# A second product from 16-bit halves, a first chunk transposed on TensorE, and three moves in the order of the work

## The diff under test

The second product of the application takes a high and a low 16-bit half of the hidden layer and of the transposed `w1`: ScalarE writes the high halves, VectorE the low ones, and 48 matmuls of 256 columns stand where 16 float32 products stood. The final `w1` is transposed through the banks `Y` in place of `Z`. The router of phase 1 lags by three chunks in place of two, and the first choice of experts in phase 1 moves behind chunk 6 in one piece. In phase 0 the first chunk is normalised on VectorE, transposed on TensorE and split from PSUM, without a DMA transpose; the rows of chunk 1 go out ahead of those of chunk 0, all loads of `x` are issued ahead of the second expert's weights, and the splits of that expert move from shared tile 4 to 6. `choice_weights` moves behind `slot_rows` in both phases. In the first attention chunk the projections of keys and values are issued ahead of the last shared product, and the gate dots ahead of its eviction.

```diff
@@ sync @@
             load_weights(0)
-            load_x(1)
-            load_x(2)
-            load_weights(1)
-            load_x(3)
-            front_out(0, 0)
-            for M in range(4, NM):
+            for M in range(1, NM):
                 load_x(M)
-            load_weights(2)
...
-            for M in range(1, NM):
+            for M in (1, 0, 2, 3, 4, 5, 6, 7):
                 front_out(0, M)
-                if M == 6:
-                    load_weights(3)
+                if M == 0:
+                    load_weights(1)
+                elif M == 3:
+                    load_weights(2)
+            load_weights(3)
@@ tensor @@
+            pe.wait_ge(dve_xn.sem, dve_xn.at(0))
+            for c in range(DC):
+                for j in range(NT):
+                    last = pe.transpose(P[4 + c][:, j * 128:(j + 1) * 128], xnf(0)[:, j, c * 128:(c + 1) * 128], ident)
+                last.then_inc(x0_ps.sem, 1)
             router(0, 0)
...
-            drain()
-
             def project_kv(c, j, dst):
...
             for j in range(NT):
                 project_kv(0, j, PA[j])
+            drain()
...
             def y_apply(a):
-                pe.wait_ge(zq_h.sem, zq_h.at(a))
-                if a > 0:
+                if a == 0:
+                    pe.wait_ge(wq_l.sem, wq_l.at(0))
+                else:
                     pe.wait_ge(pq_ok.sem, pq_ok.at(a - 1))
+                pe.wait_ge(hq_l.sem, hq_l.at(a))
                 for b in range(2):
                     for j in (2 * b, 2 * b + 1):
                         tok = slice(j * 128, (j + 1) * 128)
                         last = products(Y[b][:, (j % 2) * D:(j % 2 + 1) * D],
-                                        [(hTq(a)[:, k, tok], w1q[:, k, :]) for k in range(IC)])
+                                        [(hq(a)[:, i, k, tok], w1q[:, l, k, :]) for k in range(IC)
+                                         for i, l in ((0, 0), (1, 0), (0, 1))])
...
-                if M >= 2:
-                    router(1, M - 2)
+                if M >= 3:
+                    router(1, M - 3)
                 y_apply(M)
...
                 if u == 0:
+                    router(1, NM - 3)
                     router(1, NM - 2)
                     positions(2)
@@ scalar @@
-            front_high(0, 0)
-            split_weights(0)
-            front_high(0, 1)
-            split_weights(1)
+            split_weights(0)
+            for c in range(DC):
+                act.wait_ge(x0_ps.sem, x0_ps.at(0, c + 1))
+                copy(fx(0)[:, :, 0, c, :], P[4 + c][:, :].rearrange("p (j t) -> p j t", j=NT)).then_inc(x0_h.sem, 1)
+            front_high(0, 1)
+            front_high(0, 0)
             for u in range(2 * BEFORE[0]):
                 hidden(u)
                 if u + 2 < NM:
                     front_high(0, u + 2)
+                elif u == 6:
+                    split_weights(1)
...
                     silu(hTq(a)[:, k, :], Z[k][:, :], 1.0 / (SK * SW)).then_inc(zq_h.sem, 1)
+                    if k % 2 == 1:
+                        act.wait_ge(zq_h.sem, zq_h.at(a, k + 1))
+                        to = slice(k - 1, k + 1)
+                        copy(hq(a)[:, 0, to, :], hTq(a)[:, to, :], SH).then_inc(hq_h.sem, 1)
@@ vector @@
             front_norm(0, 0)
+            dve.wait_ge(ln_sc.sem, ln_sc.at(0))
+            for j in range(NT):
+                dve.tensor_scalar(xnf(0)[:, j, :], x[:, 0, j, :], f_rs[0][:, j:j + 1], f_nb[0][:, j:j + 1],
+                                  ALU.mult, ALU.add).then_inc(dve_xn.sem, 1)
             front_norm(0, 1)
...
+            split_weights(0)
+            for c in range(DC):
+                dve.wait_ge(x0_h.sem, x0_h.at(0, c + 1))
+                last = dve.tensor_tensor(fx(0)[:, :, 1, c, :], P[4 + c][:, :].rearrange("p (j t) -> p j t", j=NT),
+                                         fx(0)[:, :, 0, c, :], ALU.subtract)
+            last.then_inc(fx_ld[0].sem, 16)
...
-                if u == 4:
+                if u == 6:
                     split_weights(1)
...
-            choice_weights(0)
             place_experts(0)
...
             slot_rows(0)
+            choice_weights(0)
...
+            gate_dots(0)
             drain()
-            gate_dots(0)
             k_done(0)
...
+            def hidden_low(a):
+                for b in range(2):
+                    to = slice(2 * b, 2 * b + 2)
+                    dve.wait_ge(hq_h.sem, hq_h.at(a, b + 1))
+                    low(hq(a)[:, 1, to, :], hTq(a)[:, to, :], hq(a)[:, 0, to, :], SH).then_inc(hq_l.sem, 1)
...
+            hidden_low(0)
+            hidden_low(1)
             for M in range(NM):
                 add_memory(M)
                 front_norm(1, M)
-                if NB < M <= NB + 2:
-                    choose(1, 0, M - NB - 1)
+                if M + 2 < NM:
+                    hidden_low(M + 2)
                 if M < NM - 1:
                     front_low(1, M)
+                if M == NM - 2:
+                    choose(1, 0, 0)
+                    choose(1, 0, 1)
...
-                    choice_weights(1)
                     place_experts(1)
...
                     slot_rows(1)
+                    choice_weights(1)
```

More of the change, by code:

```diff
@@ L204, in row_of, with turn @@
             return half(dyn[:, at:at + 2048]).rearrange("p (q a i) -> p q a i", a=128, i=2)
+        def turn(f):
+            return 1 - f if f < 2 else f
         gel = dyn[:, 14336:15360].rearrange("p (c t) -> p c t", c=IC)
@@ L268, in macaron_kernel, with dots_g @@
         skv = dyn[:, 12288:14336].rearrange("p (j i) -> p j i", j=NT)
-        dots_g = dyn[:, 14336:17408].rearrange("p (j d) -> p j d", j=12)
+        def dots_g(c):
+            at = 0 if c == 0 else 14336
+            return dyn[:, at:at + 3072].rearrange("p (j d) -> p j d", j=12)
         def m_w1(c):
@@ L287, in macaron_kernel @@
         w0s = half(dyn[:, 15360:16384]).rearrange("p (l c i) -> p l c i", l=2, c=DC)
-        w1q = dyn[:, 16384:17408].rearrange("p (c d) -> p c d", c=IC)
+        w1q = half(dyn[:, 16384:17408]).rearrange("p (l c d) -> p l c d", l=2, c=IC)
         prq = tiles4(ov_lo[:, 4096:5120])
@@ L292, in hTq, with hq @@
             return ov_lo[:, (a % 2) * 2048:(a % 2 + 1) * 2048].rearrange("p (c t) -> p c t", c=IC)
+        def hq(a):
+            at = (8192, 12288)[a % 2]
+            return half(dyn[:, at:at + 2048]).rearrange("p (l c t) -> p l c t", l=2, c=IC)
         at_sm = [0]
@@ L324, in macaron_kernel @@
         spill = ev("weights_spilled", 2 * NU * 16)
-        reload_a, reload_b, reload_c = (ev("shared_expert_reloaded", 32), ev("experts_reloaded", 32),
-                                        ev("experts_567_lo_reloaded", 16))
+        reload_a, reload_b = ev("shared_expert_reloaded", 32), ev("experts_reloaded", 48)
         zdum = ev("dummy_rows_zeroed", 16)
         pool_c, dve_c = ev("pool_constants", 5), ev("dve_constants", 6)
-        rw_h, rw_l = ev("router_hi"), ev("router_lo")
-        sb2_h, sb2_l = ev("sb2_hi"), ev("sb2_lo")
+        small_h, small_l = ev("router_then_bias_hi", 2), ev("router_then_bias_lo", 2)
         w_hi, w_lo = ev("weights_hi", 2), ev("weights_lo", 2)
@@ L339, in macaron_kernel @@
         lg_ps = ev("logits_in_psum", NB)
+        x0_ps, x0_h = ev("first_front_in_psum", DC), ev("first_front_hi", DC)
         rt, wt_ok = ev("router_steps", 23), ev("choice_weights", 3)
@@ L360, in macaron_kernel @@
         m_up = ev("memory_updated", 5)
-        w0h, w0l = ev("w0_hi"), ev("w0_lo")
+        w0h, wq_l = ev("w0_hi"), ev("final_memory_lo", 3)
         s_st, s_mv, s_rs, s_xn = (ev("attn_stats", NT), ev("attn_mean_var", NT), ev("attn_rstd_steps", 2),
@@ L391, in macaron_kernel @@
         zq_ps, zq_h = ev("zT_apply_in_psum", IC), ev("hT_apply", IC)
+        hq_h, hq_l = ev("hT_apply_hi", 2), ev("hT_apply_lo", 2)
         yq_ps, yq_ri = ev("y_apply_in_psum", 2), ev("y_apply_rms_steps", 2)
@@ L426, in front_out @@
                 s = fx_slot(n, M)
-                sp.wait_ge(xl_ok.sem, xl_ok.at(f))
+                sp.wait_ge(xl_ok.sem, xl_ok.at(turn(f)))
                 if n == 0 and M >= 6:
@@ L432, in front_out @@
                     sp.wait_ge(mm1_ps.sem, mm1_ps.at(LAST0))
-                sp.dma_start_transpose(fx(s).rearrange("p j l c t -> p (j l c) t"),
-                                       xhl(f).rearrange("p j l d -> p (j l d)")).then_inc(fx_ld[f % 4].sem, 16)
+                if f > 0:
+                    sp.dma_start_transpose(fx(s).rearrange("p j l c t -> p (j l c) t"),
+                                           xhl(f).rearrange("p j l d -> p (j l d)")).then_inc(fx_ld[f % 4].sem, 16)
                 row = M * 4 * 128 + (1 if M >= NM // 2 else 0)
@@ L559, in _ @@
                 sp.wait_ge(fx_ld[2 + i].sem, fx_ld[2 + i].at(3))
-            sp.dma_start(ov_lo[:, lo_567], sp_lo[:, lo_567]).then_inc(reload_c.sem, 16)
+            sp.dma_start(ov_lo[:, lo_567], sp_lo[:, lo_567]).then_inc(reload_b.sem, 16)
```

(72 more changed lines are left out.)

## The computation

```python
# x: (8, 512, 256) float32
x = x + 0.5 * moe(layernorm(x))              # 256 -> 512 -> 256, gelu; softmax router, top 2 of 8, plus shared expert
xn = layernorm(x)
k, v = rmsnorm(silu(xn @ wk.T), k_norm), silu(xn @ wv.T)        # in 8 chunks of 64 tokens per row of the batch
for chunk in range(8):                        # scan: one clipped gradient step with momentum on w0, w1, ln
    pred = k_c + rmsnorm(silu(k_c @ w0.T) @ w1.T, ln)
    w0, w1, ln = update(grad(mean((v_c - pred)**2 * theta_c)), eta_c, beta_c)
q = rmsnorm(silu(xn @ wq.T), q_norm)
x = x + q + rmsnorm(silu(q @ w0.T) @ w1.T, ln)                  # memory application, final w0, w1, ln
x = x + 0.5 * moe(layernorm(x))
```

## Baseline

| what | value |
|---|---|
| time, median of 3 (lowest, highest) | 1235.16 us (1233.1, 1235.8) |
| the profiled execution: time, span | 1235.46 us, 1233.4 us |
| mean granted TensorE clock | 0.965 |
| busy: TensorE, weight load, VectorE, ScalarE, GpSimd | 90%, 68%, 60%, 54%, 36% |
| chain that ended last, by engine | PE 70%, DVE 13%, ACT 5%, POOL 4%, DMA 4%, issue 3% |
| TensorE busy in 0 to 45 us, 45 to 105 us | 22.42 us, 51.69 us |
| TensorE busy in 105 to 130 us | 4.52 us |
| TensorE busy in 830 to 914 us (application) | 75.75 us |

### Its profile

One profiled execution on the slowest core, in us unless ns is written; L12 is line 12 of the kernel. 1 busy time (PEld: TensorE's weight loads), 2 busy tenths in 40 slices (PEclk: granted clock), 3 DMA queues, 4 the chain that ended last, 5 costly groups with the idle time before them and its releaser, 6 DMA issues.

```text
span 1233.4 us, 23538 instructions
## 1 busy us (share of the span) xinstructions
PE 1114.5 (90%) x7788; PEld 842.3 (68%) x7788; DVE 744.5 (60%) x1670; ACT 666.8 (54%) x1470; POOL 443.8 (36%) x505
## 2 busy tenths in 40 slices
PE   3993799999978999999999998799988899999996
PEld 2773588888865564555645545366667788888885
DVE  5689343333355878888887795515459433334458
ACT  6883255555544555756657566345545355555552
POOL 4200577777510212122121220111220477777510
PEclk9997799999998999999999999899989899999998
DMA  9672998897521120101201100326537566767557
GB/s 306 135 223 71 205 208 219 220 222 187 115 98 48 52 69 18 52 18 51 69 18 52 29 7 18 71 84 142 98 74 302 112 146 151 150 152 151 120 196 240
DMA packets 191682, 151.03 MB, mean 122 GB/s; under 512 B 155857, under 2 KB 164178, under 8 KB 190802
## 3 DMA queue, kind: packets, MB, share of 16 engines
q1 hardware_dynamic: 176306, 108.16, 34.2%
q0 software_dynamic: 14976, 40.91, 12.4%
q10 hardware_dynamic: 288, 0.46, 0.1%
HBM read 65.61 MB, written 46.66 MB: 91 GB/s over the span
## 4 chain that ended last, share of the span: by engine, by line
PE 70%; DVE 13%; ACT 5%; POOL 4%; DMA 4%; issue 3%; SPq 1%; DVEq 0%; POOLq 0%; ACTq 0%
PE ps L699 17%; PE ps L772 7%; PE ps L774 7%; PE ps L773 7%; PE ps L791 7%; PE ps L792 7%; PE ps L793 6%; PE ps L922 4%; PE ps L955 4%; PE ps L981 3%; DMA dyn<-dyn 2%; DVE dyn L1354 1%; DVE dyn L1531 1%; DVE ov_lo L1864 1%; DVE x L1594 1%
## 5 line engine op out<-in xcount | busy, mean ns | idle before, releaser
L1354 DVE SCALAR_TENSOR_TENSOR dyn<-dyn 128x512 f16<-128x512 f32 (+1 forms) x228 | 160.2, 710 | 279.2 <-ACT dyn L1061 278.9
L1112 ACT ACTIVATE dyn<-ps,cst 128x256 f32<-128x256 f32 x440 | 182.4, 465 | 266.8 <-PE ps L774 256.8
L772 PE MATMUL ps<-dyn,ov_hi 128*128 128x256 f16 x880 | 245.8, 279 | 15.6 <-DMA dyn<-dyn 15.6
L791 PE MATMUL ps<-ov_hi,dyn 128*128 (+1 forms) x880 | 241.1, 274 | 8.3 <-DVE dyn L1354 8.3
L773 PE MATMUL ps<-dyn,ov_hi 128*128 128x256 f16 x880 | 245.8, 279 | 0.0
L774 PE MATMUL ps<-dyn,ov_lo 128*128 128x256 f16 x880 | 245.7, 279 | 0.0
L792 PE MATMUL ps<-ov_hi,dyn 128*128 (+1 forms) x880 | 241.0, 274 | 0.0
L793 PE MATMUL ps<-ov_lo,dyn 128*128 (+1 forms) x880 | 240.9, 274 | 0.0
L612 POOL DMA_INDIRECT dyn<-xd,token x156 | 158.1, 1013 | 161.4 <-DVE token L1557 110.2
L620 POOL DMA_INDIRECT yt<-dyn,dest x156 | 156.2, 1001 | 86.2 <-DVE dyn L1419 44.1
L1061 ACT ACTIVATE dyn<-dyn 128x512 f16<-128x512 f32 (+1 forms) x235 | 154.4, 657 | 25.7 <-DVE dyn L1678 7.0
(11 more groups left out here) (226 smaller groups left out, 1739.0 us busy)
## 6 DMA issues: line engine op xcount, KB each, us to landing
dyn<-yt SPq DMA_DIRECT2D x32, 512.0 KB, 4.6
dyn<-w_experts SPq DMA_DIRECT2D x10, 512.0 KB, 5.1
spill_hi<-ov_hi SPq DMA_DIRECT2D x9, 512.0 KB
spill_lo<-ov_lo SPq DMA_DIRECT2D x9, 512.0 KB
x<-x_in SPq DMA_DIRECT2D x8, 512.0 KB, 6.7
b<-w_experts SPq DMA_DIRECT2D x8, 512.0 KB, 6.0
xd<-dyn SPq DMA_DIRECT2D x8, 512.0 KB, 4.3
qd<-b SPq DMA_DIRECT2D x8, 512.0 KB, 2.7
```

The source lines that it names most:

```text
L772: pe.matmul(dst, we_hi[:, w], moving(0, c), start=c == 0, stop=False)
L791: pe.matmul(dst, hh(u)[:, k, tok], we_hi[:, w], start=k == 0, stop=False)
L1112: act.activation(gel[:, k, :], P[(u % 2) * 2 + g][:, (k % 2) * TR:(k % 2 + 1) * TR], ACT.Gelu, scale=1.0 / (SX * SW), bias=cst[:, bass.ds( ...
L1354: return dve.scalar_tensor_tensor(dst, src, scale, hi, ALU.mult, ALU.subtract)
```

## Measured

New time over old: 1.0088, so slower.

The changed kernel takes 1245.59 us (median of 4, 1244.67 to 1247.55) against 1235.47 us: a ratio of 1.0088, 95% interval 1.0071 to 1.0106. It is slower by about 10 us, outside the range that was given.

The account below looks back on a forecast made before the run. Steady application chunks were taken as bound by two loops of 12.75 us, TensorE's and one beside it. The terms, application end 3.5, start -2, choice weights -2, first attention chunk +1, were summed to no change: 1235.5 us, range 1228 to 1243.

Parts of the forecast that it names:

- the steady chunks of the application: Application of the memory: two equally long loops, one on TensorE, one beside it, were said to give rounds of 12.75 us.
- The loop through VectorE, GpSimd and ScalarE: Steady application chunks: squares, RMS, add, norm, scale and normalisation, without waiting for TensorE, were to stay at 12.75 us.
- The choice of experts now stands behind the last low half: End of the application: last router and second product wait, so that product ends 3 to 4 us later, net of gains.
- A gain of 2.5 us: Application, chunk before the last: 2.5 us saved because the choice of experts leaves that chunk.
- A gain once, about 2 us at the first chunk: Application, first chunk: the 16-bit second product saves about 2 us once, as the loop beside TensorE's stays 12.75 us.
- The start, -2 us: Start of phase 0: first router about 3 us earlier, part returned by later weight loads and splits, leaving -2 us.
- The named way to slower: Phase 0, tile 7: late weight loads also stall ScalarE by 5 us, giving 1241 us; slower overall had chance 0.33.
- The choice weights, -2 us for both phases together: Routing chains of both phases: the choice weights (0.43 us and two shorter steps) leave them, -2 us together.
- The first attention chunk, +1 us: First attention chunk: projections wait for a transpose, the last shared product follows them, keys wait for its eviction: +1 us.

## Review

### Why the prediction was wrong

The prediction said no change, 1235.5 us; the kernel took 1245.59. The step that failed is the one about the steady chunks of the application.

- **The loop through VectorE, GpSimd and ScalarE, from the addition of one chunk to that of the next, "stays 12.75 us": wrong, and the main cause.** That this loop, and not TensorE, sets the pace was right: with the second product shorter, TensorE waits 1.85 to 2.90 us in five of the rounds. But the loop grew to 14.50 us. The prediction lists the steps of the loop and puts no price on the low halves of the hidden layer, which are new on VectorE. They run exactly beside two GpSimd steps that lie in the loop, and these went from 0.20 and 1.01 us to 1.07 and 1.86 us: 1.74 us in each of six rounds, 10.4 us. With nothing changed but VectorE waiting until GpSimd is done, the steps and the loop were back at 0.20, 1.01 and 12.77 us, and the kernel at 1236.55 us.
- What makes GpSimd slow beside the low halves is argued and not shown: no run put other work of that length on VectorE in their place. The Trainium skill, "SBUF — State Buffer", section "Who interferes with whom", says that a VectorE instruction with two inputs in SBUF contends with a GpSimd instruction that reads SBUF. The trace agrees as far as it goes: both operands of the low halves lie in SBUF, and the GpSimd step that starts 0.18 us into the first half ends about where that half does (836.52 against 835.27 plus half of 2.33).
- **The choice of experts now stands behind the last low half, that of the rows which chunk 6 hands to phase 1, and the last router and second product wait for it: right, and about right in size.** TensorE waited 17.53 us, and the last interval of the additions went from 12.9 to 21.3 us. Put back alone, the choice gave 1238.91 us and an interval of 12.77. Net of the gains, the end of the last product was forecast at 3 to 4 us later than before; it came 12.1 us later (922.06 against about 910), and 2.8 us later (912.80) with the hold-up of GpSimd alone taken out.
- **A gain of 2.5 us "because the choice of experts leaves the chunk before the last": the size was right, the reason was not.** Before, the interval of the additions there was 15.25 us, as a router product waited 2.68 us for the choice. In the changed kernel it is 14.50 us, no longer than the other rounds. But with the low halves held until GpSimd was done it was 12.77 us with the choice moved and 12.76 us with the choice put back behind chunks 5 and 6: the move bought nothing there. What is left of the change that bears on this wait is the router's lag of three chunks, by which the product that needs the choice comes one chunk later; the lag was not run alone.
- **A gain once, about 2 us at the first chunk: too small.** The first addition came 3.8 us earlier, counted from the trained memory. The second product there took 5.40 us for 7.07, which is 1.67. (The estimate was 5.2 us; the row that it was made from, as many columns in 5.34 us, gives 5.34.) The first products ahead of it took 11.07 us for 12.90; TensorE's granted clock from 797 to 816 us was 0.96 after and 0.84 before, and that part is not shown to be the change's.
- **The start, -2 us: wrong in sign where it was measured, and without weight.** The first router came 3.2 us earlier (16.06 for 19.24), as said. The named way to slower, ScalarE held 5 us at tile 7 by late weights, did happen (5.01 us), and the first gather came 4.0 us later. By the last shared tiles, behind the routed ones, 0.5 us of it was left. With the loads in their old order the gather came 5.1 us earlier and the time stayed within the intervals (ratio 1.0082 for 1.0088).
- **The choice weights, -2 us for both phases together: seen in phase 1 alone.** From the last addition to the first gather of phase 1 it took 48.6 us before and 46.6 after. The three steps themselves were 0.98 us of that stretch (945.32 to 946.30); where the rest came from is not shown. In phase 0 the 1.07 us that they took (105.00 to 106.07) left the chain, but that chain ended 4.0 us later all the same.
- **The first attention chunk, +1 us: right, a little small.** The first transposed keys came 2.1 us later, 0.5 of it from phase 0. The projections waited 10.1 us for their transpose, and then took 8.04 us where 5.19 stood, at a granted clock of 0.66 where 1.00 stood.

With the hold-up alone taken out, the kernel's 1236.55 us would have been near the forecast. In part that is luck: of the start's -2 us nothing was left by the last shared tiles, and the first chunk gave nearly twice what was forecast. With both causes taken out the kernel takes 1227.37 us, 0.53% under the kernel before (0.32 to 0.74): the change carries a gain that its order of work on VectorE loses.

### What to carry to other kernels

Before work is put into the shadow of another engine's steps, look whether those steps lie in the loop that sets the pace, and whether rows show the two kinds of work side by side. An idle stretch of VectorE beside GpSimd's small steps was not free here: beside two low halves of 1.17 us each, with both operands in SBUF, a GpSimd step of 0.2 us grew more than fivefold. When two loops have the same length, shortening one moves the limit at once to the other, so every instruction added beside the other loop has to be priced there. And a step that another engine's last piece of work waits for should not be moved behind an input that comes late: here a choice that takes VectorE about 2.2 us in each of its two parts (888.79 to 890.99 us and 904.04 to 906.18 us before) came to 8.4 us at the end.

### What the runs showed of the hardware that was not expected

The kernel before already had the collision at one place, where it cost little: the scale of the last chunk runs beside the low halves of a shared tile. Timeline of GpSimd before:

```profile
917.12 0.54 POOL L592 TENSOR_SCALAR sm<-mv 128x4 f32<-128x4 f32 x1 [4.89 <-DVE mv L1388]
917.75 1.33 POOL L594 TENSOR_TENSOR sm<-sm 128x4 f32<-128x4 f32 x1
```

0.54 and 1.33 us for 0.20 and 1.01: the rows were there to warn of it. The hold-up is not symmetrical. The pair of low halves of the hidden layer took 2.33 us beside GpSimd and 2.36 us without it. And VectorE's short steps of the choice, two of them with both operands in SBUF (L1471 and L1472), ran beside a GpSimd step of 1.01 us without either growing. The timeline of GpSimd before, there:

```profile
904.49 1.01 POOL L594 TENSOR_TENSOR sm<-sm 128x4 f32<-128x4 f32 x1
```

and of VectorE:

```profile
904.66 0.29 DVE L1471 TENSOR_TENSOR dyn<-dyn 128x128 f32<-128x128 f32 x1
904.98 0.29 DVE L1472 TENSOR_TENSOR dyn<-dyn,cst 128x128 f32<-128x128 f32 x1
```

The Trainium skill, "SBUF — State Buffer", section "SBUF: two separate sides", has the port pair that VectorE and GpSimd share held for the whole instruction by whichever starts first. A GpSimd step that holds it for its whole 1.01 us does not fit these rows, and the measurement decides.

TensorE's second product took 5.40 us for the first two chunks, where nothing on TensorE waited ahead of it. Behind the five waits of 1.85 to 2.90 us in the rounds it took 7.08 us three times and 5.41 us twice, and the length of the wait alone does not decide which. Two of them in the timeline of TensorE after:

```profile
861.29 5.41 PE L707 MATMUL ps<-dyn 128*128 128x256 f16 x48 [2.82 <-DVE ov_lo L1908]
...
890.27 7.08 PE L707 MATMUL ps<-dyn 128*128 128x256 f16 x48 [1.85 <-DVE ov_lo L1908]
```

The granted clock was 1.00 (2.4 GHz) during the first and 0.76 during the second, a mean that lies between its two levels of 1.2 and 2.4 GHz. So behind three of the five waits nearly all of the 1.74 us that the shorter product saves on TensorE (5.41 for 7.15) was given back; the mean granted clock from 816 to 903 us was 0.99 before and 0.93 after.
